# Three-layer CIN kernel, fp32: the second side's H replicated by DMA instead of by TensorE, and H computed in plain fp32 by row halves

### What is the reference?

```python
X0 = r_feature_emb                    # (512, 39, 64)
X = X0
for gw, gb, cw, cb in layers:         # three layers, cw: (64, 39, m) with m = 39, 64, 64
    H = einsum('bhd,de->bhe', X0, gw) + gb
    Xn = einsum('bhd,bmd,ohm->bod', H, X, cw) + cb[None, :, None]
    pools.append(Xn.sum(axis=-1))
    X = Xn
y = concatenate(pools, -1) @ fcW.T + fcb
```

### Which lines change?

H is now made by fp32 matmuls straight from x0: the 64 rows of the contraction lie twice in the array, in rows 0 to 63 for the first four batch rows of a side and in rows 64 to 127 for the other four, and a matmul of 64 rows makes one batch row of both sides. H comes in two halves a step instead of four quarters. TensorE spreads only side 0, in two batches of four matmuls a step. Side 1 of H is stored to memory by SyncE and comes back replicated over the partitions (`load_h`). GpSimd does the side-1 products of five of the six units whole, VectorE those of the sixth (unit 3) from a PSUM bank into which ScalarE copies them; the product of the two layers' outputs moves from VectorE to GpSimd. x0 has two buffers instead of one, and x0's split is gone. The folded weights of the start are made by row halves too.

```diff
-POOL_TILES = (3, 3, 4)
 BUFS = 3
-QUARTERS = 4
-QB = SIDE_B // QUARTERS
-GW = 3 * D + 2
+SLOTS = VGROUPS + 1
+
+HALVES = 2
+QB = SIDE_B // 2 // HALVES
+GW = 3 * D + 1
 SELS = (sum(KROWS[0]) + KX[0], sum(KROWS[1]) + KX[1])
...
+POOL_UNITS = (0, 1, 2, 4, 5)
+SPREADS = 2 * SLOTS
+XREADS = 4
+COPIES = 3
...
+            def load_h(layer):
+
+                rows_ = h13_dram[layer * F:(layer + 1) * F, :]
+                src = rows_.rearrange("(v j) n -> v (j n)", v=V).unsqueeze(1).to_broadcast([V, U, VGROUPS * N])
+                sp.dma_start(hrep[0:K, layer * SLOTS:layer * SLOTS + VGROUPS, :].rearrange("p j n -> p (j n)"), src).then_inc(hrep_in[layer], 16)
+                src = rows_.unsqueeze(1).to_broadcast([F, EXTRA, N])
+                sp.dma_start(hrep[0:EXTRA * F, layer * SLOTS + VGROUPS, :], src).then_inc(hextra_in[layer], 16)
+
+            def store_h(m, buf):
+
+                sp.wait_ge(h_rest, halves_to(m, 1))
+                wait(sp, h2rep_in, m * 16)
+                wait(sp, h2extra_in, m * 16)
+                wait(sp, hrep_in[1], m * 16)
+                wait(sp, hextra_in[1], m * 16)
+                wait(sp, hrep_in[0], m * 16)
+                wait(sp, hextra_in[0], m * 16)
+                for layer in range(2):
+                    sp.dma_start(h13_dram[layer * F:(layer + 1) * F, :], hfull[REST:MH, buf, layer, :]).then_inc(h_stored, 16)
                 for side in range(2):
+                    sp.dma_start(h2_dram[:, side * N:(side + 1) * N], hfull[side * REST:side * REST + F, buf, 2, :]).then_inc(h_stored, 16)
+                sp.wait_ge(h_stored, (m + 1) * 64)
...
                 if step.has_next2:
+                    sp.wait_ge(h_made, halves_to(n + 1, 0))
+                    load_x0t(n + 2, step.buf)
                 if step.has_next:
+                    load_x0(n + 1, 1 - step.buf)
+                    store_h(n + 1, 1 - step.buf)
+                    sp.wait_ge(pool_multiplied, pool_to(step, 2))
+                    sp.wait_ge(side1_copied, n * COPIES + 1)
+                    load_h(0)
+                    load_x0_extra(n + 1, 1 - step.buf)
+                    sp.wait_ge(multiplied, units_to(step, 5))
+                    sp.wait_ge(pool_multiplied, pool_to(step, 5))
+                    sp.wait_ge(extra_multiplied, n * XREADS + 4)
                     load_h2()
+                    load_h(1)
...
-            def make_h(q, bank, m, buf):
-                if q == 0:
-                    pe.wait_ge(x0_rest, m + 1)
+            def make_h(c, bank, m, buf):
+                if c == 0:
+                    pe.wait_ge(x0t_in, (m + 1) * 16)
                 for b in range(QB):
-                    for part in range(2):
-                        last = nc.tensor.matmul(bank[0:MH, b * GW:(b + 1) * GW], x0split[:, buf, q * QB + b, 0:MH],
-                                                gwsplit[:, part, :], start=(part == 0), stop=(part == 1))
+                    for r in range(2):
+                        rows_ = slice(r * D, (r + 1) * D)
+                        last = nc.tensor.matmul(ps[0:MH, bank + r, b * GW:(b + 1) * GW], x0t_sb[rows_, buf, c * QB + b, :], gw_sb[rows_, :],
+                                                start=True, stop=True)
                 last.then_inc(h_made, 1)
-            def quarter(q, m, buf):
-                pe.wait_ge(h_rest, m * QUARTERS + q)
-                make_h(q, hbank, m, buf)
-            def spread_v(buf, t):
-                layer, j = unit(t)
-                for side in range(2):
-                    nc.tensor.matmul(ring[t][side][0:krows(t), :], vsel[layer][j][0:KH, :], hsplit[0:KH, buf, side, layer, :],
-                                     start=True, stop=True).then_inc(spread, 1)
-            def spread_extra(buf, layer):
-                for side in range(2):
-                    nc.tensor.matmul(xring[layer][side][0:KX[layer], :], xsel[layer][0:KH, :], hsplit[0:KH, buf, side, layer, :],
-                                     start=True, stop=True).then_inc(extra_spread, 1)
+            def next_h(c, m, buf):
+                pe.wait_ge(h_rest, m * HALVES + c)
+                make_h(c, H_BANKS, m, buf)
+            def spread_bank(buf, layer, b):
+                by = xsel[layer] if b == VGROUPS else vsel[layer][b]
+                nc.tensor.matmul(by_row(spread_banks[b][0:by.shape[1], :]), by[0:KH, :], hsplit[0:KH, buf, :, layer, :],
+                                 start=True, stop=True).then_inc(spread, 1)
+            def spread_b(step):
+                n = step.n
+                pe.wait_ge(multiplied, units_to(step, 2))
+                pe.wait_ge(extra_multiplied, n * XREADS + 1)
+                for b in range(SLOTS):
+                    spread_bank(step.buf, 1, b)
+            def spread_a_of_next(step):
+                n = step.n
+                pe.wait_ge(h_rest, halves_to(n + 1, 1))
+                pe.wait_ge(multiplied, units_to(step, 5))
+                pe.wait_ge(extra_multiplied, n * XREADS + 3)
+                for b in range(SLOTS):
+                    spread_bank(1 - step.buf, 0, b)
...
+                if t in POOL_UNITS:
+                    pe.wait_ge(pool_multiplied, pool_to(step, t))
                 for i in range(TILES):
-                    if i == TILES - POOL_TILES[j]:
-                        pe.wait_ge(pool_multiplied, units_to(step, t))
...
             def run(step):
                 n, buf = step.n, step.buf
+                if step.has_next:
+                    next_h(1, n + 1, 1 - buf)
                 if step.first:
+                    pe.wait_ge(c1_loaded, 16)
+                contract(step, 0)
+                contract(step, 1)
+                if step.first:
+                    pe.wait_ge(sel_done, 2)
+                spread_b(step)
+                contract(step, 2)
+                if step.has_next2:
+                    next_h(0, n + 2, buf)
+                if step.first:
+                    pe.wait_ge(c2_loaded, 80)
+                contract(step, 3)
+                contract(step, 4)
+                if step.has_next:
+                    spread_a_of_next(step)
+                contract(step, 5)
...
+            def heads(c, bank, m, buf):
+                act.wait_ge(h_made, halves_to(m, c))
+                made = h_in_banks(bank)
+                nc.scalar.copy(of_half(hsplit[0:F, buf, :, :, :].rearrange("h b l e -> h b (l e)"), c), made[0:F, :, :, 0:2 * D])
+                nc.scalar.activation(of_half(h3sum[0:MH, bass.ds(m * SIDE_B, SIDE_B)].unsqueeze(2), c)[:, :, :, 0],
+                                     made[0:MH, :, :, 3 * D], ACT.Identity, bias=gb3sum[0:MH, :]).then_inc(h_head, 1)
+            def copy_side1(slot, k):
+                nc.scalar.copy(side1_bank[0:k, :], hrep[0:k, slot, :]).then_inc(side1_copied, 1)
+            def copy_extra_a(n):
+                act.wait_ge(hextra_in[0], (n + 1) * 16)
+                wait(act, extra_multiplied, n * XREADS)
+                copy_side1(VGROUPS, KX[0])
+            def copy_first_b(step):
+                n = step.n
+                act.wait_ge(hrep_in[1], (n + 1) * 16)
+                act.wait_ge(extra_multiplied, n * XREADS + 2)
+                copy_side1(SLOTS, KB[0])
+            def copy_extra_b(step):
+                n = step.n
+                act.wait_ge(hextra_in[1], (n + 1) * 16)
+                act.wait_ge(side1_read, n + 1)
+                copy_side1(SLOTS + VGROUPS, KX[1])
...
+            def rests(c, bank, m, buf):
+                dve.wait_ge(h_head, halves_to(m, c))
+                made = h_in_banks(bank)
+                split = hsplit[:, buf, :, :, :].rearrange("h b l e -> h b (l e)")
+                nc.vector.tensor_tensor(out=of_half(split[REST:MH, :, :], c), in0=made[0:F, :, :, 0:2 * D],
+                                        in1=of_half(split[0:F, :, :], c).bitcast(F32), op=ALU.subtract)
+                if c == 0:
+                    wait(dve, h_stored, (m - 1) * 64)
+                for r in range(2):
+                    out = hfull[:, buf, :, :].rearrange("h l (r c b e) -> h r c b l e", r=2, c=HALVES, e=D)[:, r, c, :, :, :]
+                    last = nc.vector.tensor_tensor(out=out, in0=made[0:MH, r, :, 0:3 * D].rearrange("h b (l e) -> h b l e", e=D),
+                                                   in1=gb_sb[0:MH, :].rearrange("h (l e) -> h l e", e=D).unsqueeze(1).to_broadcast([MH, QB, 3, D]),
+                                                   op=ALU.add)
+                last.then_inc(h_rest, 1)
...
+                if t not in POOL_UNITS:
+                    dve.wait_ge(side1_copied, n * COPIES + 2)
+                    nc.vector.tensor_tensor(out=prod[0:k, buf, 1, :, :], in0=side1_bank[0:k, :].unsqueeze(1).to_broadcast([k, TILES, N]),
+                                            in1=x[:, :, N:2 * N], op=ALU.mult).then_inc(side1_read, 1)
+                dve.wait_ge(spread, n * SPREADS + layer * SLOTS + j + 1)
```

(221 more changed lines are left out.)

282 lines of the change are left out of this document (61 added, 221 removed).

### What did one profiled run look like?

One profiled execution on the slowest core, in us unless ns is written; L12 is line 12 of the kernel. 1 busy time (PEld: TensorE's weight loads), 2 busy tenths in 40 slices (PEclk: granted clock), 3 DMA queues, 4 the chain that ended last, 5 costly groups with the idle time before them and its releaser, 6 DMA issues.

```text
span 976.6 us, 13531 instructions
## 1 busy us (share of the span) xinstructions
PE 944.7 (97%) x4370; PEld 388.8 (40%) x4370; DVE 792.4 (81%) x913; ACT 287.0 (29%) x681; POOL 798.4 (82%) x237
## 2 busy tenths in 40 slices
PE   2979999999999999999999999999999999999997
PEld 1324444444444444444344444444444444444432
DVE  6368988888988888888888898888898888888884
ACT  3223322333332232232232332233333223223221
POOL 4558888889888889888888888888988888988884
PEclk9989999999999999999999999999999999999999
DMA  7534544544554544554554554454454454455340
GB/s 195 184 144 186 217 175 173 215 168 166 222 186 163 214 183 156 211 207 155 200 199 161 190 216 168 179 215 168 166 222 186 163 214 181 155 213 205 150 184 1
DMA packets 27313, 177.19 MB, mean 181 GB/s; under 512 B 4125, under 2 KB 4999, under 8 KB 19420
## 3 DMA queue, kind: packets, MB, share of 16 engines
q1 hardware_dynamic: 27300, 177.02, 48.8%
HBM read 171.49 MB, written 5.51 MB: 181 GB/s over the span
## 4 chain that ended last, share of the span: by engine, by line
PE 93%; DMA 2%; issue 1%; POOL 1%; POOLq 1%; SPq 1%; ACT 0%; DVE 0%
PE ps L349 68%; PE ps L331 10%; PE ps L355 6%; PE ps L318 5%; PE ps L336 4%; DMA cw_sb<-cw_dram 2%; POOL prod L713 1%; PE ps L366 1%; POOLq L76 1%; ACT hpool L471 0%; SPq L228 0%; SPq L277 0%; SPq L233 0%; DVE x2g L604 0%; DVE ysum L606 0%
## 5 line engine op out<-in xcount | busy, mean ns | idle before, releaser
L349 PE MATMUL ps<-prod,c 117*64 117x512 f32 (+1 forms) x3072 | 692.0, 599 | 7.1 <-POOL prod L713 7.1
L713 POOL TENSOR_TENSOR prod<-hpool,x0rep 117x1536 f32<-117x1536 f32 (+1 forms) x96 | 381.3, 3990 | 106.5 <-ACT hpool L471 99.7
L713 POOL TENSOR_TENSOR prod<-hpool,h2rep 126x1536 f32<-126x1536 f32 (+2 forms) x96 | 366.6, 3834 | 40.6 <-ACT hpool L471 40.6
L349 PEld LDWEIGHTS ps<-prod,c 117*64 117x64 f32 (+1 forms) x3072 | 216.1, 137 | 384.7 <-issue 363.6
L579 DVE TENSOR_TENSOR prod<-ps,x0rep 117x2048 f32<-117x2048 f32 x96 | 219.3, 2285 | 25.6 <-PE ps L331 24.8
L471 ACT COPY hpool<-ps 117x512 f32<-117x512 f32 x192 | 106.5, 588 | 453.0 <-PE ps L331 452.3
L579 DVE TENSOR_TENSOR prod<-ps,h2rep 117x2048 f32<-117x2048 f32 (+1 forms) x96 | 219.3, 2284 | 21.8 <-PE ps L331 21.8
L331 PE MATMUL ps<-hsplit,sel 104*117 104x512 f32 (+1 forms) x384 | 119.7, 421 | 5.8 <-DVE h2full L566 5.8
L560 DVE TENSOR_TENSOR hsplit<-ps,hsplit 39x256 fp32r<-39x256 f32 x256 | 108.2, 422 | 8.7 <-ACT h3sum L459 3.1
L597 DVE TENSOR_TENSOR prodx<-ps,h2rep 120x512 f32<-120x512 f32 x64 | 41.2, 686 | 80.2 <-PE ps L336 80.2
L456 ACT CAST hsplit<-ps 39x256 fp32r<-39x256 f32 x256 | 93.9, 367 | 8.2 <-POOL hsplit L696 3.7
(11 more groups left out here) (42 smaller groups left out, 221.4 us busy)
## 6 DMA issues: line engine op xcount, KB each, us to landing
h2rep<-h_scratch SPq DMA_DIRECT2D x32, 2016.0 KB
x0rep<-x0h_dram SPq DMA_DIRECT2D x32, 1872.0 KB
h2rep<-h_scratch SPq DMA_DIRECT2D x32, 480.0 KB
x0rep<-x0e_dram SPq DMA_DIRECT2D x32, 468.0 KB
x0t_sb<-x0t_dram SPq DMA_DIRECT2D x64, 156.0 KB, 9.0
h_scratch<-h2full SPq DMA_DIRECT2D x64, 78.0 KB
cw_sb<-cw_dram SPq DMA_DIRECT2D x1, 640.0 KB, 4.5
cw_sb<-cw_dram SPq DMA_DIRECT2D x1, 624.0 KB, 18.0
```

What stands on the lines that cost most here:

```text
L349: last = nc.tensor.matmul(acc[side * O:(side + 1) * O, :], weights[0:k, j * TILES + i, :], prod[0:k, t % BUFS, side, i, :], start=(j == 0 ...
L713: nc.gpsimd.tensor_tensor(out=prod[0:k, t % BUFS, 1, own, :], in0=hpool[0:k, t % VGROUPS, :].unsqueeze(1).to_broadcast([k, tiles, N]), in1 ...
```

### How long did it take before?

| | |
|---|---|
| time, median of 3 runs | 981.03 us (978.77 to 981.6) |
| the profiled execution, its own time | 978.42 us |
| its span in the profile | 976.6 us |
| TensorE (PE) busy | 944.7 us, 97% |
| GpSimd (POOL) busy | 798.4 us, 82% |
| VectorE (DVE) busy | 792.4 us, 81% |
| ScalarE (ACT) busy | 287.0 us, 29% |
| DMA | 177.19 MB, 48.8% of 16 engines |
| mean granted TensorE clock | 0.995 of full speed |
| chain of work that ended last | PE 93%, DMA 2%, others 1% or less each |

### Did it help?

Slower: a run takes 4.2% more time than it did.

The kernel got slower: 1021.44 us, median of four runs (1016.5 to 1025.43), beside 979.9 us before on the same chip, a ratio of 1.042 (95% interval 1.037 to 1.048). The forecast was 948 us. The profiled execution's span is 1020.5 us, 43.9 us more than before.

What follows compares the result with a forecast made beforehand. TensorE, busy for 97% of the span, was taken to set the time, its step falling from 29.00 to 28.1 us. 981 less 29 over 32 steps and 4 at the start gave 948 us, between 922 and 978.

Steps and rivals of the forecast that it cites:

- the loop of loads: H2 and layer 2's H land 14 us after VectorE's last read; 12 us of products close a 26 us loop, under the step.
- added bytes: DMA loads: they grow from 5.3 to about 7 MB a step, with bursts at some 300 GB/s.
- strongest way to the other side: Loads under 240 GB/s, or H's row halves not overlapping: a step of 29.6 us, about 1000 us in all; no chance given.
- TensorE's terms: TensorE's step: spreads saved against costlier H, falling by about 0.9 us to 28.1, by 29 us over 32 steps.
- Eight spreads fewer: TensorE: eight of sixteen spreads go, about 0.25 us each, saving 2.0 us a step.
- H in fp32: TensorE: sixteen matmuls of 193 columns, 32 records, 2.7 us; with some weight loads exposed 3.2 us against 2.1 before.
- The other engines: Engines besides TensorE must stay below 28 us a step: GpSimd 24 us, VectorE about 25.5 us.
- GpSimd's products: GpSimd, each step: five products of 4.56 us and about 1.2 us for the last one, 24 us.
- its 25.5: VectorE: about 25.5 us a step, at 2.29 us for 2048 columns, with the wider additions of H.
- The start: Before the steps: loses the splits of x0 and half of the folded weights' time, about 4 us.

### Why was the prediction wrong?

**The main cause.** The change routes side 1's H through memory, and SyncE issues the load of the next x0, 1872 KB, ahead of H's stores of 312 KB. The stores then land some 7 us after they are issued, and the next replicas can be loaded only after that. Replicas landing, stores, issue of the next loads, replicas landing is a loop of 29 to 30 us, longer than TensorE's step. Moving the issue of x0's load behind the stores, with the same bytes, cut SyncE's wait for the stores from 7.1 to 0.5 us a step and the step from 30.36 to 27.89 us; the kernel took 945.2 us in place of 1021.4, 3.3% less than before the change. The DMA engines were also busy for 677 us in place of 738 for these bytes; how much of the gain that is was not separated.

**What failed in the prediction: the loop of loads.** It closed a loop of 26 us from VectorE's last read over 14 us of loads and 12 us of products, and held that it stays under the step. That loop exists: with x0's load moved it sets the step, at 27.6 us: 16.1 us from the first load's issue to the last landing and 11.4 us of products. (At its own 300 GB/s the 3.4 MB make 11 us; for the other 3 of its 14 us the prediction gives no source.) But it was the shorter of two. The step that failed is the one that left the stores of H out of the path. The prediction counted the added bytes and put at nothing what SyncE does in between: the stores wait until the replicas of the step before have landed, they queue behind x0, and the loads wait for the stores. That loop took 29.35 us in the step read and 30.36 on average. Its waits and its order could be read from SyncE's program in the diff; its length could not. The prediction's strongest way to the other side named loads below 240 GB/s; but while the replicas were under way, 290 GB/s moved (us of the stretch, busy of each engine, granted clock, DMA share, GB/s):

```profile
468.60:484.10 15.50, 15.30 (x74) 5.25 (x72) 9.14 (x9) 2.61 (x5) 15.40 (x5) 1.00 0.89 290
```

And the same 240 MB with x0's load moved took 945 us, so the bytes did not force 1021 us. That run comes near the forecast of 948 us by luck: the loop of loads sets its step, and not TensorE.

**The wait for the scratch is not the cause alone.** With two scratch buffers in turn the stores were issued as soon as H was made, but landed 14 us later in the step read, SyncE waited 11.7 us a step for them, and the kernel took 1024.7 us. The Trainium skill, "DMA: Bandwidth & Descriptors", section "Queues, rings and completion order", says that each DMA engine consumes descriptors in ring order and that a semaphore's increment lands only after every earlier write of that engine. The traces agree: the stores were reported landed 7.4 us after issue with x0's load ahead of them, and 14 us with the replicas' loads ahead too, while SyncE waited 0.5 us a step for them with x0's load behind.

**TensorE's terms were right in direction, and one was mis-sized.** Eight spreads fewer were to save 2.0 us a step and H in fp32 to cost 3.2 us in place of 2.1, a step of 28.1 us. Without the loads of H, where TensorE again sets the pace, a step took 27.09 us against 29.00 before. The term that was off is H: the prediction counted sixteen fp32 matmuls a step, but one matmul makes a batch row of both sides, so there are eight, 0.90 us for four, 1.8 us a step. (That takes 1.4 us off the forecast step, to 26.7; the other 0.4 us were not traced.) Plain fp32 by row halves thus costs less than the 2.1 us that the two fp32r passes took. The row halves do overlap, at least in part. The estimate: a contraction's record of 512 columns takes 0.222 us with two halves of the array at work, so 0.443 us by itself; 193 columns with one half at a time would take 0.167 us, and the eight records of four matmuls 1.34 us, not 0.90. The Trainium skill, "TensorE: Matmul & The Clock Gate", section "Part 3: Packing small matmuls — row/col tiling", says that matmuls in different row groups of the array run at the same time; this trace agrees, with 0.90 us against the estimate of 1.34.

**The other engines had the room that was forecast.** GpSimd's products took 4.55 us each and the last one 1.28, as forecast. VectorE is busy for 22.4 us a step (717.9 over 32), not 25.5; its subtraction and additions of H are 3.4 us of that (43.8 and 65.4 over 32). The prediction gave no terms for its 25.5, so which of them was too large stays open. With side 1's H not reloaded the kernel took 917.9 us and TensorE had 92% of the chain, so whole units on GpSimd and spreads in two batches cost nothing that the step shows.

**The start got no shorter.** Forecast were 4 us less. Outside 32 steps lie 976.6 - 32 x 29.00 = 48.6 us before and 1020.5 - 32 x 30.36 = 49.0 us after, an estimate that takes all steps as equal, so nothing was gained. The first contraction begins at 46.5 us in place of 34.3, because VectorE waits 13.0 us for the second set of selectors, now queued behind the first step's loads, and copies it before the second product. The chain that ended last does not go that way, however: it goes through the store of the folded weights, issued behind the same loads (start us, us, what), on which SyncE waits before it issues the next step's loads.

```profile
29.92 20.40 DMA vt_scratch<-vt_sb
...
50.34 0.81 SPq L328
```

### What carries over to other kernels?

When data goes from an engine through memory and back, write down the whole cycle, with the wait for the old readers, the store, what is queued ahead of it, the issue of the loads and their landing; here that cycle's time of 30.36 us, and not the bytes, set the step. Issue small transfers that others wait for ahead of large prefetches on the same queue: moving one load behind four stores was worth 76 us here. A wait taken away ahead of a transfer's issue gains nothing if the queue then holds the transfer for as long: 1024.7 us in place of 1021.4.

### What did the runs show of the hardware?

A wait of TensorE cost more than its length. After the change it stood still for 3.59 and 1.25 us about 455 us; its granted clock then was 0.51 for some 4 us, the lower of its two levels, 1.2 in place of 2.4 GHz. The 32 records of a contraction took 9.16 us instead of 7.09, and eight records of H 1.52 us instead of 0.90 (start us, us, releaser of the wait in brackets):

```profile
455.43 1.52 PE L348 MATMUL ps<-gw_sb,x0t_sb 64*103 64x193 f32 x8 [3.59 <-DMA x0t_sb<-x0t_dram]
...
458.20 9.16 PE L388 MATMUL ps<-prod,c 126*64 126x512 f32 x32 [1.25 <-DVE prod L564]
...
488.40 7.09 PE L388 MATMUL ps<-prod,c 126*64 126x512 f32 x32 [0.80 <-DVE prod L564]
```

The windows of the kernel after (us of the stretch, busy of each engine, granted clock, DMA share, GB/s):

```profile
451.80:458.20 6.40, 1.56 (x11) 0.94 (x9) 4.55 (x3) 2.42 (x5) 5.05 (x2) 0.80 0.80 245
458.20:462.50 4.30, 4.30 (x12) 1.27 (x14) 4.30 (x3) 0.00 (x0) 3.94 (x1) 0.51 0.20 74
```

TensorE was not on the chain that ended last here, so this lengthened its work without being the cause of the slower kernel; with side 1's H not reloaded the clock was 1.00 over the 29 steps.
